# Mixtures of experts: router and expert stages merged, weights spread in four row tiles, leaky function on ScalarE and GpSimd

### What does this kernel compute?

```python
scores = softmax((x @ wt.T + repeat(g @ wg.T, s)) / 2)
topk_w, topk_idx = top_k(scores, 2);  topk_w /= topk_w.sum(-1) + 1e-20
gp = leaky(einsum('th,ehm->etm', x, w_gate));  up = einsum('th,ehm->etm', x, w_up)
y_all = einsum('etm,emh->eth', gp * up, w_down)
y = (y_all[topk_idx] * topk_w).sum(1)
p = leaky(x @ sw_gate) * (x @ sw_up) @ sw_down
return y + p                      # leaky(x) = x if x >= 0 else 0.01 * x
```

### What was edited?

One function `mixture` takes the place of the two stages. TensorE makes the logits and then all gate and up products, in three pairs of PSUM banks; the routing runs on VectorE beside them, and after eight steps TensorE turns the weights, which stand four times over at rows 0, 32, 64 and 96. ScalarE takes gate and up products out of PSUM; leaky(x) is made as 0.01 x + 0.99 relu(x), the two terms by ScalarE, the addition by GpSimd, which also multiplies gate by up. When all that is done, the weights are spread for four steps at a time by four matmuls of 32 rows in four row tiles, VectorE multiplies each step by its weights, and TensorE makes the down products. In the SiLU mixture the selection matrix itself holds the replacement of experts, where before the table of weights was multiplied by it. The filler matmuls during the routing go; 8 at the start stay. The loads of gate and up weights come in halves with semaphores of their own.

```diff
-def gated_experts(nc, name, x_cols, wg, wu, wd, sg, chunk, n_chunks, leaky, cT, C, dst):
...
+def mixture(nc, name, x_cols, router, wg, wu, wd, dst, C, norm, temper=1.0, group=None, shared=None, similarity=None):
...
+    leaky = shared is not None
+    chunk = DH if leaky else P
     per = P // chunk
-    steps = [(c, h) for c in range(n_chunks) for h in range(B)]
-    if sg is not None:
-        steps = [(-1, h) for h in range(B)] + steps
+    chunks = E * chunk // P
+    first = B if leaky else 0
+    steps = [(-1, h) for h in range(first)] + [(c, h) for c in range(chunks) for h in range(B)]
+    K = len(steps)
+    QUAD, ROWS = 4, 32
+    RING = (0, 1, 2, 3, 6, 7)
+    TURN = 8
...
+        r4 = st.sb("r4", [P, NT, QUAD, ROWS])
+        cT4 = st.sb("cT4", [P, TOK])
+        sel = st.sb("sel", [P, chunks, P])
+        us = st.sb("us", [P, 3, N])
+        gs = st.sb("gs", [P, 3, N])
+        hid = st.sb("hid", [P, K, N])
...
+        ps = st.ps("ps", [P, 8, N])
+        L = ps[:, 6, 0:NT * E].rearrange("p (t e) -> p t e", e=E)
+        cnt = ps[:, 7, 0:E].unsqueeze(1)
...
+        def step_bank(k):
+
+            return RING[(k - first) % len(RING)]
...
+            half = chunks * P // 2
+            sp.dma_start(gate[:, 0:half], wg[:, 0:half]).then_inc(w_in, 16)
+            sp.dma_start(up[:, 0:half], wu[:, 0:half]).then_inc(w_in, 16)
+            sp.dma_start(gate[:, half:2 * half], wg[:, half:2 * half]).then_inc(w_in2, 16)
+            sp.dma_start(up[:, half:2 * half], wu[:, half:2 * half]).then_inc(w_in2, 16)
+            if similarity is not None:
+                sp.wait_ge(sim_clear, 1)
+                for q in range(QUAD):
+                    sp.dma_start(sim[q * ROWS:q * ROWS + E, 0, :], similarity).then_inc(sims_in, 16)
+            if leaky:
+                sp.dma_start(sw[:, 2, :], shared[2]).then_inc(d_in, 16)
+            sp.dma_start(down[:, :, :], wd.rearrange("(c p) n -> p c n", p=P)).then_inc(d_in, 16)
+            def turn():
+                pe.wait_ge(w_ready, 1)
+                for t in range(NT):
+                    last = pe.transpose(ps[:, 6 + t // TPB, (t % TPB) * P:(t % TPB + 1) * P], r4[:, t, :, :],
+                                        C.ident[:, :])
+                    if t % TPB == TPB - 1:
+                        last.then_inc(turned, 1)
+
+            def spread(j):
+                for q in range(QUAD):
+                    k = first + QUAD * j + q
+                    c, h = steps[k]
+                    rows = slice(q * ROWS, (q + 1) * ROWS)
+                    last = pe.matmul(ps[:, step_bank(k), :], sel[rows, c, :], cT4[rows, h * N:(h + 1) * N],
+                                     start=True, stop=True, tile_position=(q * ROWS, 0))
+                last.then_inc(b_out, 1)
+
+            def out(k):
+                c, h = steps[k]
+                w = sw[:, 2, :] if c < 0 else down[:, c, :]
+                last = pe.matmul(ps[:, 4 + h, :], w, hid[:, k, :], start=k < B, stop=k >= K - B, skip_group_check=True)
+                if k >= K - B:
+                    last.then_inc(y_out, 1)
+
+            keep_busy(pe, ps[:, 0, :], C, 8)
+            pe.wait_ge(loaded, n_loads)
+            if group:
+                pe.wait_ge(gb_ready, 1)
+            for t in range(NT):
+                last = pe.matmul(L[:, t, :], x_cols[:, t * P:(t + 1) * P], ws[:, :], start=True, stop=not group)
+                if group:
+                    last = pe.matmul(L[:, t, :], gb[:, t // TPB, :], wc[:, :], start=False, stop=True)
+            last.then_inc(logits, 1)
+            for k, (c, h) in enumerate(steps):
+                if similarity is not None and k == 6:
+                    pe.wait_ge(mask_ready, 1)
+                    for t in range(NT):
+                        last = pe.matmul(cnt[:, 0, :], C.ones[:, :], oh1[:, t, :], start=t == 0, stop=t == NT - 1)
+                    last.then_inc(counted, 1)
+                if k == TURN:
+                    turn()
+                if c < 0:
+                    pe.wait_ge(s_in, 32)
+                elif c < chunks // 2:
+                    pe.wait_ge(w_in, 32)
+                else:
+                    pe.wait_ge(w_in2, 32)
+                if k >= 3:
+                    pe.wait_ge(g_in, k - 2)
+                    pe.wait_ge(u_in, k - 2)
+                g, u = (sw[:, 0, :], sw[:, 1, :]) if c < 0 else (gate[:, c * P:(c + 1) * P], up[:, c * P:(c + 1) * P])
+                x = x_cols[:, h * N:(h + 1) * N]
+                pe.matmul(ps[:, 2 * (k % 3), :], g, x, start=True, stop=True).then_inc(g_out, 1)
+                pe.matmul(ps[:, 2 * (k % 3) + 1, :], u, x, start=True, stop=True).then_inc(u_out, 1)
+            pe.wait_ge(d_in, 32 if leaky else 16)
+            pe.wait_ge(g_in, K)
+            pe.wait_ge(u_in, K)
+            for k in range(first):
+                pe.wait_ge(p_in, k + 1)
+                out(k)
+            pe.wait_ge(sel_ready, 1)
+            pe.wait_ge(spread_in, 2)
+            spread(0)
+            for k in range(first, K):
+                done = k - first
+                pe.wait_ge(scaled, done + 1)
+                if done % QUAD == 1 and done + QUAD < K - first:
+                    spread(done // QUAD + 1)
+                out(k)
...
+        @block.scalar
+        def _(act):
+            load_table(act, st, ACT.Exp, x_cols[:, 0:1])
+            act.wait_ge(shifted, 1)
+            act.activation(s[:, :, :], s[:, :, :], ACT.Exp, scale=temper).then_inc(expd, 1)
+            if not leaky:
+                load_table(act, st, ACT.Silu, x_cols[:, 0:1])
+            for k in range(K):
+                act.wait_ge(g_out, k + 1)
+                if leaky:
+                    act.activation(hid[:, k, :], ps[:, 2 * (k % 3), :], ACT.Copy, scale=0.01).then_inc(small, 1)
+                    if k >= 3:
+                        act.wait_ge(p_in, k - 2)
+                    act.activation(gs[:, k % 3, :], ps[:, 2 * (k % 3), :], ACT.Relu, scale=0.99).then_inc(g_in, 1)
+                else:
+                    act.activation(hid[:, k, :], ps[:, 2 * (k % 3), :], ACT.Silu).then_inc(g_in, 1)
+                act.wait_ge(u_out, k + 1)
+                if k >= 3:
+                    act.wait_ge(p_in, k - 2)
+                act.activation(us[:, k % 3, :], ps[:, 2 * (k % 3) + 1, :], ACT.Copy).then_inc(u_in, 1)
+                if k == TURN - 1:
+                    act.wait_ge(turned, 2)
+                    act.activation(cT4[:, N:2 * N], ps[:, 7, :], ACT.Copy).then_inc(spread_in, 1)
+            act.wait_ge(y_out, 2)
+            act.activation(dst[:, N:2 * N], ps[:, 5, :], ACT.Copy)
...
+            for k in range(K):
+                if leaky:
+                    pool.wait_ge(small, k + 1)
+                    pool.wait_ge(g_in, k + 1)
+                    pool.tensor_tensor(hid[:, k, :], hid[:, k, :], gs[:, k % 3, :], ALU.add).then_inc(big, 1)
+                    pool.wait_ge(big, k + 1)
+                pool.wait_ge(g_in, k + 1)
+                pool.wait_ge(u_in, k + 1)
+                pool.tensor_tensor(hid[:, k, :], hid[:, k, :], us[:, k % 3, :], ALU.mult).then_inc(p_in, 1)
...
+            dve.tensor_tensor(r4[:, :, :, 0:E], r[:, :, :].unsqueeze(2).to_broadcast([P, NT, QUAD, E]),
+                              den[:, :].unsqueeze(2).unsqueeze(3).to_broadcast([P, NT, QUAD, E]), ALU.mult)\
+                .then_inc(w_ready, 1)
...
+            dve.wait_ge(turned, 1)
+            dve.tensor_copy(cT4[:, 0:N], ps[:, 6, :]).then_inc(spread_in, 1)
+            for k in range(first, K):
+                if (k - first) % QUAD == 0:
+                    dve.wait_ge(b_out, (k - first) // QUAD + 1)
+                dve.wait_ge(p_in, k + 1)
+                dve.tensor_tensor(hid[:, k, :], hid[:, k, :], ps[:, step_bank(k), :], ALU.mult).then_inc(scaled, 1)
+            dve.wait_ge(y_out, 1)
+            dve.tensor_copy(dst[:, 0:N], ps[:, 4, :])
```

More of the change, by code:

```diff
@@ L1467, in _ @@
                 dve.tensor_copy(cT[:, :], moved[:, :])
-def gated_experts(nc, name, x_cols, wg, wu, wd, sg, chunk, n_chunks, leaky, cT, C, dst):
+def mixture(nc, name, x_cols, router, wg, wu, wd, dst, C, norm, temper=1.0, group=None, shared=None, similarity=None):
+    leaky = shared is not None
+    chunk = DH if leaky else P
     per = P // chunk
-    steps = [(c, h) for c in range(n_chunks) for h in range(B)]
-    if sg is not None:
-        steps = [(-1, h) for h in range(B)] + steps
-    with Stage(nc, name) as st:
[L1480 to L1490, removed]
-        block = st.block()
+    chunks = E * chunk // P
[5 more added lines that the diff above has]
+    TURN = 8
+    with Stage(nc, name) as st:
+        gate = st.sb("gate", [P, chunks * P])
+        up = st.sb("up", [P, chunks * P])
+        down = st.sb("down", [P, chunks, D])
+        sw = st.sb("sw", [P, 3, P])
+        ws = st.sb("ws", [P, E])
+        wc = st.sb("wc", [DH, E])
+        gcol = st.sb("gcol", [DH, B])
+        gb = st.sb("gb", [DH, B, P])
```

(122 more changed lines are left out.)

### What did one profiled run look like?

The page is one execution under the profiler, slowest core; times in us unless marked ns, Lnnn a source line. Parts: engine busy times, 40 slices in busy tenths (PEclk is TensorE's granted clock), DMA queues, the critical chain, the costliest instruction groups (busy, mean ns, idle before and its releaser), DMA issues. The chain is left out here.

```text
span 2477.9 us, 35078 instructions
## 1 busy us (share of the span) xinstructions
PE 2091.5 (84%) x11511; PEld 1143.8 (46%) x11580; DVE 1292.7 (52%) x3511; ACT 947.5 (38%) x2408; POOL 230.3 (9%) x407
## 2 busy tenths in 40 slices
PE   3799799879969866997588798988888886899799
PEld 2455445535543333555335633444454553455543
DVE  4777457647733453674545543335344343777233
ACT  1566156446611121662113412313344342566133
POOL 0011000001100000110000000002242240001000
PEclk8999979989979897999799988989888998899899
DMA  2710200022100002220000002200000002400021
GB/s 55 183 40 1 69 6 1 11 73 71 38 27 0 17 4 63 65 65 7 22 2 1 4 16 69 68 17 6 15 0 15 10 5 65 117 1 1 15 73 59
DMA packets 85952, 85.32 MB, mean 34 GB/s; under 512 B 23494, under 2 KB 62826, under 8 KB 85802
## 3 DMA queue, kind: packets, MB, share of 16 engines
q1 hardware_dynamic: 85802, 83.45, 12.1%
HBM read 82.70 MB, written 16.42 MB: 40 GB/s over the span
## 5 line engine op out<-in xcount | busy, mean ns | idle before, releaser
L117 ACT ACT_TABLE_LOAD x40 | 51.3, 1283 | 260.9 <-PEq L90 260.9
L773 ACT ACTIVATE l1b_at_S<-l1b_at_S,l1b_at_nmax 128x513 f32<-128x513 f32 (+3 forms) x128 | 71.2, 557 | 57.1 <-DVE l1b_at_nmax L817 45.5
L773 ACT ACTIVATE l0b_at_S<-l0b_at_S,l0b_at_nmax 128x513 f32<-128x513 f32 (+3 forms) x128 | 71.2, 556 | 57.1 <-DVE l0b_at_nmax L817 45.5
L773 ACT ACTIVATE l0a_at_S<-l0a_at_S,l0a_at_nmax 128x512 f32<-128x512 f32 (+3 forms) x128 | 71.0, 555 | 48.3 <-DVE l0a_at_nmax L817 48.3
L817 DVE CUSTOM_DVE_ANT_0 l1b_at_S<-l1b_at_psS,l1b_at_bias,l1b_nnull 128x512 f32<-128x512 f32 (+3 forms) x128 | 65.2, 548 | 45.7 <-PE l1b_at_psS L707 37.0
L817 DVE CUSTOM_DVE_ANT_0 l0b_at_S<-l0b_at_psS,l0b_at_bias,l0b_nnull 128x512 f32<-128x512 f32 (+3 forms) x128 | 65.2, 548 | 45.6 <-PE l0b_at_psS L707 36.7
L773 ACT ACTIVATE l3b_at_S<-l3b_at_S,l3b_at_nmax 128x513 f32<-128x513 f32 (+3 forms) x128 | 71.2, 556 | 45.6 <-DVE l3b_at_nmax L817 45.5
L773 ACT ACTIVATE l0c_at_S<-l0c_at_S,l0c_at_nmax 128x513 f32<-128x513 f32 (+3 forms) x128 | 71.1, 556 | 44.0 <-DVE l0c_at_nmax L817 43.9
L2018 DVE TENSOR_TENSOR l2f_x_hid<-l2f_x_a,l2f_x_cb 128x512 f32<-128x512 f32 x64 | 44.3, 693 | 77.8 <-ACT l2f_x_a L1999 76.5
L817 DVE CUSTOM_DVE_ANT_0 l3b_at_S<-l3b_at_psS,l3b_T,l3b_nnull 128x512 f32<-128x512 f32 (+3 forms) x128 | 65.1, 547 | 36.7 <-PE l3b_at_psS L707 36.7
L2018 DVE TENSOR_TENSOR l3f_x_hid<-l3f_x_a,l3f_x_cb 128x512 f32<-128x512 f32 x64 | 44.3, 692 | 76.5 <-ACT l3f_x_a L1999 75.3
(11 more groups left out here) (1102 smaller groups left out, 4903.3 us busy)
## 6 DMA issues: line engine op xcount, KB each, us to landing
bias_copies_l0c<-bias_table_l0c SPq DMA_DIRECT2D x1, 5112.0 KB, 27.3
bias_copies_l0a<-bias_table_l0a SPq DMA_DIRECT2D x1, 5112.0 KB, 28.0
bias_copies_l3b<-bias_table_l3b SPq DMA_DIRECT2D x1, 5112.0 KB, 26.8
l0c_T<-bias_copies_l0c SPq DMA_DIRECT2D x4, 1024.0 KB, 8.9
l0a_T<-bias_copies_l0a SPq DMA_DIRECT2D x4, 1024.0 KB, 9.8
l0b_at_bias<-in_fside_16xSxS SPq DMA_DIRECT2D x16, 256.0 KB, 3.9
l1b_at_bias<-in_fside_16xSxS SPq DMA_DIRECT2D x16, 256.0 KB, 3.9
l2f_x_w<-in_L_ffn_W SPq DMA_DIRECT2D x16, 256.0 KB, 2.9
```

The lines of the kernel that those rows point to most:

```text
L117: act.activation(st.sb(f"table_{func.name}{n}", [P, 1])[:, :], x, func, scale=0.0)
L773: act.activation(x, x, ACT.Exp, bias=nmax[:, s % 2, qt, h:h + 1], scale=-1.0, accum_out=rsum[:, s % 2, qt, h:h + 1]).then_inc(probs, 1)
```

### How long did it take before?

| what | before |
|---|---|
| time, median of 3 runs | 2493.23 us (2487.9 to 2496.56) |
| profiled execution, time | 2479.69 us |
| profiled execution, span | 2477.9 us |
| TensorE (PE) busy | 2091.5 us, 84% |
| VectorE (DVE) busy | 1292.7 us, 52% |
| ScalarE (ACT) busy | 947.5 us, 38% |
| GpSimd (POOL) busy | 230.3 us, 9% |
| granted TensorE clock, mean | 0.91 |

### What was predicted before the run?

TensorE was taken as the limit of the mixture stages, but only after the router, with no expert work under the routing. Leaky stages save 68 us and SiLU 33 us, together 101 us, giving 2392 us, range 2370 to 2425 us.

### Did it help?

Change in run time: -4.0%.

The changed kernel takes 2394.34 us (median of 4 runs, 2388.21 to 2397.78), the kernel before 2493.41 us: ratio 0.9602, 95% interval 0.9574 to 0.9631, so 99 us less. All comparisons here leave disturbed runs out. The profiled execution took 2388.21 us (span 2386.4 us), the fastest of the four; the other times of the profile are from that one.

A forecast was written before the change was run, and what follows sets the result against it.

The forecast's parts named there:

- The leaky stage saves 17 us, four times, 68 us: Four leaky mixtures, logits to last copy: each falls from 54.0 to 37 us, 68 us saved in all.
- 33 us off the SiLU stage: SiLU mixture with the similarity matrix: 84.8 us falls to about 50 us; with slightly earlier logits, 33 us was taken off.
- 3.5 us for a low clock, the turning and the counts: SiLU stage: an allowance of 3.5 us beside its 32 products at 0.86 us, within the stage's about 50 us.
- A GpSimd pass over 512 columns takes 1.25 us with its wait: Added GpSimd passes: 1.25 us each, estimated from 2.35 us for 1024 columns; two per leaky step, one for SiLU.
- Four row tiles overlap, about 1 us for four spreads: Weight spreads on TensorE: four steps' weights spread at once, since 16 score products of 32 rows took 1.12 us.
- GpSimd paces the first phase: Leaky gate and up phase: GpSimd's 2.5 us per step is slower than two matmuls; products end some 25 us after logits.
- The down products, spreads and ends, 12 us: End of a leaky stage: ten down products at 0.86 us, two spreads at 1 us, 1.5 us for first scaling and last copy.
- The strongest way to the other side: GpSimd's passes take twice as long beside VectorE's, starved TensorE falls to half clock: leaky stage 73 us, whole kernel 2536 us.

### Why was the prediction right?

2392 us was forecast, 2394 us measured. The main cause is the removal of work and waiting from TensorE's path in the five mixture stages, in two parts that were each undone alone. First, the gate and up products now run while VectorE makes the routing: with TensorE made to wait for the routing again the kernel took 2428.1 us, 34 us more. Second, the weights of four steps are spread at once in four row tiles: with the same four matmuls one after the other over all rows it took 2423.5 us, 29 us more. With both undone it took 2464.3 us, so 70 of the 99 us are these two. The other 25 or so are what went with the stage boundary and the lone spreads. They were not taken apart in full, but with both undone the first product still came 9.3 us after the logits in the SiLU mixture and 7.2 us in a leaky one, where the kernel before took 20.5 and 13.9; and the kernel before with 14 fillers in place of 30 in each leaky routing was 9 us faster (2 to 10 by the interval). What the move of the leaky function from VectorE to ScalarE and GpSimd is worth by itself no run shows.

- "The leaky stage saves 17 us, four times, 68 us": by the two traces 16.8, 16.5, 16.7 and 15.3 us, 65 us together. "33 us off the SiLU stage": 35.2 us. The forecast took 50 us for that stage from the logits to the last copy, which would save 34.8, and went down to 33 because the logits start earlier; but earlier logits add to the saving. It measured 51.4 us, and the logits were read 1.8 us earlier in the stage (5.7 us after the router's load is issued, 7.5 before): two small errors that nearly cancel. The stages together gave 100.5 us for the 101 forecast. The forecast's 3.5 us for a low clock, the turning and the counts had no row behind it; the trace after shows 1.7 us for the counts (725.86 to 727.56) and 0.9 us for the turning (731.08 to 731.95), at a granted clock of 1.00.
- "A GpSimd pass over 512 columns takes 1.25 us with its wait": it took 1.27 us, and the two passes of a step some 2.6 us.
- "Four row tiles overlap, about 1 us for four spreads": 1.07 us from start to start, and 3.43 us with the same four over all rows in turn. The Trainium skill, "TensorEngine Tiling (Array Packing)", Key Properties, says that tiles operate independently, so that matmuls in different tiles run in parallel; these numbers agree.
- "GpSimd paces the first phase" was only a part of the truth. TensorE and ScalarE keep their own pace of 1.7 us for a step until the three buffers between them and GpSimd are full, and in `l1c` only the last three steps wait; TensorE loses 2.82 us there. With GpSimd's addition left out (the 0.99 relu term missing from the value) the kernel took 2387.1 us, 7 us less by the medians, and the four leaky stages were 1.6 to 2.6 us shorter from the logits on: GpSimd sets the end of the phase, and by about 2 us a stage. The forecast's size for the phase came out near (25 us; measured 22.9, from 782.14 to 805.00) since it allowed for TensorE running ahead.
- "The down products, spreads and ends, 12 us" measured 14.4 (805.00 to 819.39 in `l1c`): after the wait the first spread took 2.09 us and not 1.14. The granted clock was 0.88 in that stretch, 0.50 during that spread and 1.00 from 810 on. This and the point above cancel: 37 us forecast, 37.2 measured, and that the two agree so closely is luck.
- The strongest way to the other side needed GpSimd's passes twice as long and a starved TensorE at half clock throughout. The passes were 1.27 us, and the granted clock 0.92 in the product phase of `l1c` (782 to 805): 0.50 in its first 3.6 us only.

What the forecast did not price is that VectorE's routing slows down beside GpSimd, from 6.1 us to 13.9 us in `l1c`. TensorE did not wait for it, because it turns the weights only after eight steps of products: the weights were ready at 796.02, and TensorE ended the sixteenth product at 797.87.

### What carries over to other kernels?

Put independent large matmuls, not fillers, under a chain of small VectorE operations, and place the point where the chain's result is used so late that the chain may run twice as long. Where a matmul contracts over few rows and there are many of them, write the operand four times over, at rows 0, 32, 64 and 96, and issue them as a group of row tiles: the group here cost 1.07 us and not 3.43. Before giving a slow engine a share of the work, look at how many buffers stand between it and the engine that matters: GpSimd was slower for each step than TensorE here (2.6 us against 1.7), and with three buffers between them TensorE waited 2.8 us at the end of a leaky stage's ten steps.

### What was not expected of the hardware?

- The clock and the rows in use. With the four spreads one after the other on rows 0 to 31 only, the kernel took 2461.0 us; with the same order and the same waits over all 128 rows, 2423.5 us. In the SiLU mixture the granted clock was 0.78 in the first (748 to 786.5) and 1.00 in the second (749.4 to 777): after a first group of 32-row matmuls a second group took 7.19 us, twice the 3.60 of the full rows. So the time of four spreads in turn is the smaller part of what one tile costs, 29 of 67 us; the other 37 us went with the use of 32 rows in one tile. Which of the two, the few rows or the placement in one tile, brings the clock down was not tested, and it did not stay down: the third and fourth group on the same 32 rows took 3.70 and 3.69 us, at a granted clock of 1.00 (768.7 to 786). In four tiles at once the clock stayed at 1.00 in the same phase (746.7 to 766.4).
- VectorE beside GpSimd. While GpSimd adds or multiplies 128x512 values out of SBUF (1.27 us), VectorE's operations with two operands, 0.22 us on 128x64 values otherwise, take 0.96 to 1.31 us: they end as GpSimd's pass ends (790.71 plus 1.19 is 791.90, GpSimd's pass 790.54 plus 1.27 is 791.81). A TENSOR_REDUCE with one operand kept its 0.22 us in the middle of a pass (788.11). A TENSOR_SCALAR with one tensor operand on 128x8 values did wait (793.23: 1.19 us, where it takes 0.17 us with GpSimd idle). The Trainium skill, "SBUF — State Buffer", Who interferes with whom, says that a VectorE instruction with two SBUF inputs contends with a GpSimd instruction that reads SBUF, that the ports they share are an exclusive lock, and that the order of issue decides who blocks. For the operations with two operands the trace agrees.
